# Correlation waits for the peak subtraction, the gate product runs a tile ahead, and the search rounds and last sparse blocks move

## The chip, the cores and the metric

One core of a Trainium2 chip runs one program. The metric is the device time of one execution in microseconds (us), median of three runs. The core's engines are TensorE (PE; PEld is its weight load), VectorE (DVE), ScalarE (ACT), GpSimd (POOL) and SyncE (SP), which issues the DMAs. They run their own instruction lists and meet at semaphores.

## The reference, cut to what matters

`x` has 32 rows of 64 positions and 512 columns, so 2048 tokens: 16 tiles of 128 tokens. All arithmetic is in float32.

```python
s = silu(x @ w_gate.T)                     # 2048 x 1376
s[the 688 smallest |s| of each token] = 0  # exactly 688 per token
x = layernorm(x + (s * (x @ w_up.T)) @ w_down.T)
# autocorrelation of Q = x with K = V = context, 8 heads of 64, along the 64 positions:
corr = ifft(fft(q) * conj(fft(k))).real
w, idx = top_k(corr, 8); w = softmax(w)
out = sum_i w[i] * v[min(idx[i] + pos, 63)]
x = layernorm(x + out)
# H = x W + b, plus a low-rank term mixed by a softmax over 8 experts, then layernorm
```

## The kernel before, in words

Each float32 operand of a product is split into a high and a low part (`hi`, `lo`): a cast on ScalarE makes the high part, a subtraction on GpSimd (`low`, L1542) or VectorE the low one, and a product is three matmuls (`three`, L424: high by high, high by low, low by high).

**Phase 1** (`iteration1`, driven by `phase1`, L378) is the gated product with the sparse middle, one tile of tokens an iteration. Iterations 0 to 3 and 14, 15 are written out, 4 to 13 run in a hardware loop of two. The engines' lists are written by hand. In iteration n, TensorE does `gate` (36 matmuls of tile n), `count_far` (a 1x1 product for tile n-1), `up` in three column groups (36 matmuls), and, for tile n-1, `turn_sparse` in three blocks (transposes, L604) and `down` (33 matmuls). ScalarE takes Silu and the magnitudes of tile n (L1352, L1354) and four rounds of `weigh` (L1360), which count how many magnitudes lie under the threshold; VectorE answers each with `search_move` (L906 to L911) and the next `weigh` waits for it. `search_end` (L919 to L932) then takes a last count (L919), sends to TensorE whether a token is far off, and picks the last few values with max8 and match_replace; `exact_search` reads that answer back and normally does nothing; `sparsify` (L979) writes the sparse values. Each transposed block is cast by ScalarE (`copy_st`, L1343, L1346) and its low part made by VectorE (`split_sparse`, L990, L993). `norm1_stats` and `norm1_apply` (L1010 to L1021) are the first layernorm, a tile later. The transposed block, the low part and the next transposes share one PSUM bank, so block r+1 waits until block r is split.

**Phase 2** (`iteration2`, from `phase2`, L388) is the autocorrelation and the expert part: `spectra`, `long_spectra`, `correlation` (L731), `delay_peaks`, `delay_shifts`, `delay_picks` on VectorE (max8, subtraction of the peak L1120, match_replace L1130), the exponentials on ScalarE, the weights `wgt` on GpSimd (L1614, L1617), `turn_weights` (L714), `weight_spectra`, `weight_product` (L1107), `delayed_sum` (L788), then for tile m-3 `norm2_stats` (L1080 to L1085), four small GpSimd instructions (L1589 to L1596), `apply_norm2` on ScalarE (L1423), `turn_x2` (L740) and the products of the expert part. `correlation(m)` waits for `cross_product(m)` (L1098) and for the weights of tile m-1.

Between the phases the first two phase-2 iterations are interleaved with the last tile of phase 1: before, the blocks of tile 15 are turned inside `iteration2` of m = 1 through `beside`.

The buffer `xt` is loaded by SP when the last splitting of it is over; GpSimd's low halves run in the order of its list.

## Time and profile before

| | |
|---|---|
| median of 3 runs | 679.98 us (679.74 to 680.05) |
| profiled execution | 679.43 us, span 677.4 us |
| busy: PE, PEld | 611.6 us (90%), 476.9 us (70%) |
| busy: DVE, ACT, POOL | 492.6 us (73%), 297.4 us (44%), 202.1 us (30%) |
| chain that ended last | PE 67%, POOL 12%, DVE 8%, issue 6%, ACT 5% |
| mean granted clock of TensorE | 0.969 |

The span runs from the first to the last instruction of the profiled execution. A share of busy time is a mean over stages: the chain of waits and the timelines say, stage by stage, which engine the others wait for. The chain is followed back from the last instruction to what released each step.

### The profile page before, as it was taken

The numbers are of one execution on the slowest core, as the hardware profiler recorded it, in microseconds if no ns is written. First come the engines' busy times: TensorE is split into PE (matmuls) and PEld (weight loads), VectorE is DVE, ScalarE is ACT, GpSimd is POOL, SyncE is SP. The second block draws the span as 40 slices with busy tenths as digits, with TensorE's granted clock in tenths as the row PEclk, the third lists the DMA queues.
The fourth block names the chain that finished last, engine by engine and source line by source line (L and its number), as shares of the span: only waits on it lengthen the run. The fifth ranks groups of instructions, "written<-read, shape, count | busy, mean of one in ns | idle before, by whom it ended". The sixth has DMA issues, their size and how long they took to land.

```text
span 677.4 us, 10552 instructions
## 1 busy us (share of the span) xinstructions
PE 611.6 (90%) x3088; PEld 476.9 (70%) x3088; DVE 492.6 (73%) x1390; ACT 297.4 (44%) x505; POOL 202.1 (30%) x264
## 2 busy tenths in 40 slices
PE   6969999999999999999999978689989989978695
PEld 5758888888888888888888856366666656655462
DVE  5877677767767867776776786667877877876476
ACT  5742643453363364345336364235435435423126
POOL 0423001010010100101001033556765765655405
PEclk9988999999999999999999998789999999999888
DMA  8600101101000100000000164423343343230006
GB/s 362 206 0 16 32 1 32 31 1 31 31 0 30 31 31 0 31 31 0 31 31 2 32 179 133 141 75 101 97 115 101 90 113 93 74 82 1 1 0 248
DMA packets 23666, 44.70 MB, mean 66 GB/s; under 512 B 5232, under 2 KB 6128, under 8 KB 23632
## 3 DMA queue, kind: packets, MB, share of 16 engines
q1 hardware_dynamic: 23632, 44.30, 21.3%
q8 instruction: 15, 0.25, 0.1%
q14 instruction: 19, 0.16, 0.1%
HBM read 23.31 MB, written 4.19 MB: 41 GB/s over the span
## 4 chain that ended last, share of the span: by engine, by line
PE 67%; POOL 12%; DVE 8%; issue 6%; ACT 5%; DMA 1%; SPq 0%; ACTq 0%; POOLq 0%; DVEq 0%
PE ps L426 17%; PE ps L428 17%; PE ps L427 17%; PE ps L731 5%; PE ps L604 3%; POOL picked L1614 3%; POOL x1sl L1542 2%; POOL csl L1542 2%; POOL wgt L1617 2%; PE ps L771 2%; DVE tstat L1288 1%; PE ps L563 1%; PE ps L714 1%; POOL x_all L1581 1%; ACT x1sh L1403 1%
## 5 line engine op out<-in xcount | busy, mean ns | idle before, releaser
L1360 ACT ACTIVATE side<-mag,search 128x1376 int8<-128x1376 f32 x64 | 92.5, 1445 | 18.4 <-DVE search L899 13.9
L1352 ACT ACTIVATE s<-ps 128x1376 f32<-128x1376 f32 x16 | 21.1, 1320 | 148.8 <-PE ps L428 146.4
L426 PE MATMUL ps<-wdh,sth 128*128 128x512 f32 (+1 forms) x176 | 72.9, 414 | 0.0
L428 PE MATMUL ps<-wdh,stl 128*128 128x512 f32 (+1 forms) x176 | 70.8, 402 | 0.0
L427 PE MATMUL ps<-wdl,sth 128*128 128x512 f32 (+1 forms) x176 | 70.3, 399 | 0.0
L426 PE MATMUL ps<-wuh,xsh 128*128 128x512 f32 (+1 forms) x168 | 64.6, 385 | 0.0
L428 PE MATMUL ps<-wgh,xsl 128*128 128x512 f32 (+1 forms) x168 | 62.1, 370 | 0.0
L427 PE MATMUL ps<-wgl,xsh 128*128 128x512 f32 (+1 forms) x168 | 62.1, 370 | 0.0
L428 PE MATMUL ps<-wuh,xsl 128*128 128x512 f32 (+1 forms) x168 | 62.1, 370 | 0.0
L427 PE MATMUL ps<-wul,xsh 128*128 128x512 f32 (+1 forms) x168 | 62.1, 370 | 0.0
L426 PE MATMUL ps<-wgh,xsh 128*128 128x512 f32 (+1 forms) x168 | 62.1, 369 | 0.0
L1542 POOL TENSOR_TENSOR xsl<-x_all,xsh 128x512 fp32r<-128x512 f32 x15 | 19.4, 1294 | 138.9 <-ACT xsh L1328 138.9
L731 PEld LDWEIGHTS ps<-ic,cross 128*128 128x128 f32 x256 | 32.9, 208 | 39.3 <-issue 33.7
L731 PE MATMUL ps<-ic,cross 128*128 128x128 f32 x256 | 35.4, 296 | 26.4 <-POOL wgt L1617 21.0
L1537 POOL TENSOR_TENSOR rstd<-mv,presets 128x1 f32<-128x1 f32 x16 | 3.0, 190 | 184.4 <-DVE mv L1015 184.4
L990 DVE TENSOR_TENSOR stl<-ps,sth 128x512 fp32r<-128x512 f32 (+1 forms) x48 | 28.9, 602 | 29.1 <-ACT sth L1343 19.6
L1343 ACT CAST sth<-ps 128x512 fp32r<-128x512 f32 (+1 forms) x48 | 24.7, 515 | 47.5 <-PE ps L604 47.4
L1429 ACT CAST wtsh<-ps 128x512 fp32r<-128x512 f32 x16 | 9.4, 586 | 80.2 <-PE ps L714 80.2
L1107 DVE TENSOR_TENSOR spec<-vhat,ps 128x1024 f32<-128x1024 f32 x32 | 37.5, 1212 | 2.7 <-PE ps L435 2.7
L428 PEld LDWEIGHTS ps<-wdh,stl 128*128 128x128 f32 (+1 forms) x176 | 33.6, 191 | 8.0
L427 PEld LDWEIGHTS ps<-wdl,sth 128*128 128x128 f32 (+1 forms) x176 | 33.8, 192 | 7.1
L426 PEld LDWEIGHTS ps<-wdh,sth 128*128 128x128 f32 (+1 forms) x176 | 33.7, 191 | 6.6
(226 smaller groups left out, 1547.5 us busy)
## 6 DMA issues: line engine op xcount, KB each, us to landing
vhat<-vhat SPq DMA_DIRECT2D x32, 256.0 KB, 3.7
x_all<-xT_dram SPq DMA_DIRECT2D x16, 256.0 KB, 2.8
x_all<-x_dram SPq DMA_DIRECT2D x16, 256.0 KB, 2.7
cx<-ctx_in_dram SPq DMA_DIRECT2D x16, 256.0 KB, 2.9
khat<-vhat SPq DMA_DIRECT2D x32, 128.0 KB, 2.0
khat<-vhat SPq DMA_DIRECT2D x64, 64.0 KB, 2.0
out_dram<-tout SPq DMA_DIRECT2D x16, 256.0 KB, 2.1
x_all<-w_gateT_dram SPq DMA_DIRECT2D x4, 688.0 KB, 6.2
```

The source lines that it names most:

```text
L426: nc.tensor.matmul(out_ap, lhsT=a[0], rhs=b[0], start=start, stop=False)
L427: nc.tensor.matmul(out_ap, lhsT=a[0], rhs=b[1], start=False, stop=False)
L428: return nc.tensor.matmul(out_ap, lhsT=a[1], rhs=b[0], start=False, stop=stop)
L604: mm = nc.tensor.transpose(ps_st[0:rows(k), j * P:(j + 1) * P], cand[:, k * P:k * P + rows(k)], ident[:])
L731: mm = nc.tensor.matmul(ps_corr[:, j * P:(j + 1) * P], lhsT=cross[:, 1 - p, h, j * P:(j + 1) * P], rhs=ic[:, h], start=(h == 0), stop=(h = ...
L990: last = nc.vector.tensor_tensor(flat[1], ps_st[:, 0:(full - k0) * P], flat[0].bitcast(F32), ALU.subtract)
L1107: nc.vector.tensor_tensor(spec[:, row], both[:, :, row], ps_w[row].unsqueeze(1).to_broadcast([P, 2, D]), ALU.mult).then_inc(spec_ready, 1)
L1343: last = nc.scalar.copy(st[0][:, k0:full].rearrange("p k t -> p (k t)"), ps_st[:, 0:(full - k0) * P])
L1352: nc.scalar.activation(s[:, p], ps_gate[:, 0:I], ACT.Silu).then_inc(silu_done, 1)
L1360: nc.scalar.activation(side[:], mag[:, p], ACT.Sign, bias=thr[:], scale=-1.0, accum_out=balance[:]).then_inc(balanced, 1)
L1542: return nc.gpsimd.tensor_tensor(out_ap, raw, hi.bitcast(F32), ALU.subtract)
L1614: nc.gpsimd.tensor_tensor(flat[0], flat[1], flat[0], ALU.subtract).then_inc(kept_exps, 1)
```

## The change

The gate product of tile n+1 is done in iteration n, between `up` and the transposes; its input has a split of its own (`xg`, in the buffers of the sparse blocks), so each tile is split twice. `silu` and `magnitude` of tile n+1 run at the end of iteration n. On VectorE, `search_start` follows `search_end` directly, the moves are spread over the layernorm, the exact search, `sparsify` and `times_up`, the last count (`search_count`) is taken at the end of the same iteration, and `split_sparse` follows it. Iteration 15 has an order of its own (`soon`). Tile 15's blocks are turned ahead of `iteration2` of m = 1, and `correlation` waits for the peak subtraction of tile m-1 (the tenth step of `delay_step`) in place of its weights. The residual is loaded a tile later.

```diff
     def load_tile(n):
-        wait(sp, xt_lo, n)
+        wait(sp, xs_lo, n)
         sp.dma_start(xt, xT[n]).then_inc(xt_in, 16)
-        load_residual(n - 2)
+        if not isinstance(n, int) or n >= 3:
+            load_residual(n - 3)
...
+    def count_far(n):
+        if isinstance(n, int) and n == 1:
+            pe.wait_ge(preset, 4)
+        pe.wait_ge(far_known, n)
+        nc.tensor.matmul(ps_far, lhsT=far[:], rhs=one_each[:], start=True, stop=True).then_inc(far_counted, 1)
...
+        def gate_next(g):
+            if not a or isinstance(n, int) and n == NT - 1:
                 return
-            pe.wait_ge(xt_hi, n + 1)
-            pe.wait_ge(xt_lo, n + 1)
-            wait(pe, silu_done, n)
-            if isinstance(n, int) and n == 0:
-                first_wide(wg, ps_gate, 0, gate_done)
-            else:
-                for g in range(NG):
-                    wide(wg, ps_gate, g, gate_done)
+            if g == 0:
+                pe.wait_ge(xg_hi, n + 1)
+                pe.wait_ge(xg_lo, n + 1)
+                pe.wait_ge(silu_done, n + 1)
+            wide(xg, wg, ps_gate, g, gate_done)
...
         if isinstance(n, int) and n == NT:
-            count_far()
-            iteration2(*FIRST2[1], beside=turn_first)
+            turn_sparse(0)
+            turn_sparse(1)
+            down(0, 4)
             turn_sparse(2)
-            down(4, KI)
+            iteration2(*FIRST2[1], beside=lambda: down(4, KI))
             return
-        gate()
-        if isinstance(n, int) and n == 1:
-            up(0)
-            up(1)
-            up(2)
-            count_far()
+        late = isinstance(n, int) and n == 1
+        up(0)
+        if c and not late:
+            count_far(n)
+        up(1)
+        if late:
+            count_far(n)
+        up(2)
+        gate_next(0)
+        gate_next(1)
+        if not late:
             turn_sparse(0)
-        else:
-            count_far()
-            up(0)
-            up(1)
+        gate_next(2)
+        if late:
             turn_sparse(0)
-            up(2)
         turn_sparse(1)
         down(0, 4)
         turn_sparse(2)
...
         def correlation():
             pe.wait_ge(crossed, m)
-            wait(pe, wgt_ready, m - 1)
+            if not isinstance(m, int) or m >= 2:
+                pe.wait_ge(delay_step, (m - 2) * DELAY_STEPS + TOPN + 2)
...
         if beside:
-            beside(0)
-            beside(1)
+            beside()
...
+    pe.wait_ge(xs_hi, 1)
+    pe.wait_ge(xs_lo, 1)
+    first_wide(wg, ps_gate, 0, gate_done)
     phase1(pe, iteration1)
+    pe.wait_ge(st_lo, 3 * NT - 3)
+    count_far(NT)
...
+        def search_count():
+            dve.wait_ge(moved, (n + 1) * (len(DAMP) + 1))
+            nc.vector.tensor_scalar(below[:], mag[:, p], thr[:], float(-AIM), ALU.is_le, ALU.add,
+                                    accum_out=miss[:]).then_inc(end_step, 1)
+            dve.wait_ge(end_step, n * END_STEPS + 1)
+            nc.vector.tensor_scalar(far[:], miss[:], miss[:], SLACK2, ALU.mult, ALU.is_gt).then_inc(far_known, 1)
...
         def search_end():
             end = Steps(dve, end_step, t, END_STEPS)
-            dve.wait_ge(moved, (t + 1) * (len(DAMP) + 1))
+            end.k = 1
             wait(dve, st_done, t * 3)
-            end.did(nc.vector.tensor_scalar(below[:], mag_t, thr[:], float(-AIM), ALU.is_le, ALU.add, accum_out=miss[:]))
             end.settle()
...
-        last = isinstance(n, int) and n == NT
-        if c:
+        if isinstance(n, int) and n == NT:
             search_end()
-        if last:
-            iteration2(*FIRST2[0])
-        if d:
             norm1_stats()
-        if c:
             exact_search()
             sparsify()
-        late = a and not (isinstance(n, int) and n == NT - 1)
-        if d and not late:
+            split_sparse(0)
             norm1_apply()
-        if last:
-            iteration2(*FIRST2[1], beside=split_sparse)
+            split_sparse(1)
+            iteration2(*FIRST2[0])
+            split_sparse(2)
+            iteration2(*FIRST2[1])
             return
-        if a:
+        if not a:
+            norm1_stats()
+            norm1_apply()
+            return
+        if isinstance(n, int) and n == 0:
+            split_late(LATE[1])
             search_start()
-        first = isinstance(n, int) and n == 0
-        if first:
-            split_late(LATE[1])
+            split_late(LATE[2])
             search_move(0)
-            split_late(LATE[2])
             search_move(1)
             dve.wait_ge(const_in, 16 * 2)
             dve.wait_ge(exact_in, 16 * 2)
+            times_up(0)
+            times_up(1)
+            times_up(2)
+            search_move(2)
+            search_move(3)
+            search_count()
+            return
+        search_end()
+        search_start()
+        if d:
+            norm1_stats()
+        search_move(0)
+        exact_search()
+        search_move(1)
+        sparsify()
+        search_move(2)
+        soon = isinstance(n, int) and n == NT - 1
+        if soon:
+            split_sparse(0)
         times_up(0)
-        if a and not first:
-            search_move(0)
-        split_sparse(0)
-        times_up(1)
-        if a and not first:
-            search_move(1)
-        split_sparse(1)
-        times_up(2)
-        if a:
-            search_move(2)
+        if not soon:
+            times_up(1)
+            times_up(2)
+        search_move(3)
+        if soon:
+            norm1_apply()
+            split_sparse(1)
+            times_up(1)
+            times_up(2)
+        search_count()
+        if not soon:
+            split_sparse(0)
+            split_sparse(1)
         split_sparse(2)
-        if d and late:
+        if d and not soon:
             norm1_apply()
-        if a:
-            search_move(3)
...
+    def split_x_gate(n):
+        act.wait_ge(xt_in, n * 16 + 16)
+        if isinstance(n, int) and n == 2:
+            act.wait_ge(gate_done, 2 * NG)
+        wait(act, down_done, n - 2)
+        nc.scalar.copy(xg[0], xt).then_inc(xg_hi, 1)
+    def silu(n, p):
+        act.wait_ge(gate_done, n * NG + NG)
+        wait(act, sparse, n - 1)
+        nc.scalar.activation(s[:, p], ps_gate[:, 0:I], ACT.Silu).then_inc(silu_done, 1)
+    def magnitude(n, p):
+        act.wait_ge(silu_done, n + 1)
+        nc.scalar.activation(mag[:, p], s[:, p], ACT.Abs, accum_out=mag_sum[:]).then_inc(mag_done, 1)
...
-            if isinstance(n, int) and n == 1 and r == 1:
-                act.wait_ge(up_done, 2 * NG)
+            if r == 1 and gate_next:
+                act.wait_ge(gate_done, n * NG + 2 * NG)
...
         if isinstance(n, int) and n == NT:
-            iteration2(*FIRST2[1], beside=copy_st)
+            copy_st(0)
+            copy_st(1)
             copy_st(2)
+            iteration2(*FIRST2[1])
             act.wait_ge(ffn_in, 16)
             nc.scalar.copy(wfs[0][:], wf_raw[:]).then_inc(ffn_hi, 1)
             return
+        first = isinstance(n, int) and n == 0
+        if gate_next:
+            split_x_gate(n + 1)
         if a:
-            silu()
             weigh(0)
-        copy_st(0)
+            weights(2 * KD)
+            weigh(1)
+            weights(2 * KD + 1)
+            weigh(2)
+        if not a or isinstance(n, int) and n == NT - 1:
+            copy_st(0)
+        if first:
+            split_x(1)
+            weights(2 * KD + 2)
         if a:
-            if isinstance(n, int) and n == 0:
-                split_x(1)
-            weigh(1)
-        copy_st(1)
-        if a:
-            weights(2 * KD)
-            if not isinstance(n, int) or 0 < n < NT - 1:
-                split_x(n + 1)
-            weigh(2)
-            if isinstance(n, int) and n == NT - 1:
+            weigh(3)
+        if first:
+            weights(2 * KD + 3)
+            silu(1, 1)
+            weights(2 * KD + 4)
+            magnitude(1, 1)
+            weights(2 * KD + 5)
+        elif gate_next:
+            split_x(n + 1)
+            copy_st(0)
+            copy_st(1)
+            silu(n + 1, 1 - p)
+            copy_st(2)
+            magnitude(n + 1, 1 - p)
+        else:
+            copy_st(1)
+            copy_st(2)
...
     def split_x(n):
-        pool.wait_ge(xt_hi, n + 1)
-        if isinstance(n, int) and n == 1:
-            low(xs_second[1], xt, xs_second[0]).then_inc(xt_lo, 1)
-            return
-        wait(pool, up_done, n * NG)
-        low(xs[1][:], xt, xs[0][:]).then_inc(xt_lo, 1)
+        pool.wait_ge(xs_hi, n + 1)
+        low(xs[1][:], xt, xs[0][:]).then_inc(xs_lo, 1)
+    def split_x_gate(n):
+        pool.wait_ge(xg_hi, n)
+        low(xg[1], xt, xg[0]).then_inc(xg_lo, 1)
...
     def iteration1(n, p, a, c, d):
+        gate_next = a and not (isinstance(n, int) and n == NT - 1)
+        if gate_next:
+            split_x_gate(n + 1)
         if d:
             pool.wait_ge(ln1_step, n * LN_STEPS - LN_STEPS)
             wait(pool, x1_ready, n - 2)
             rsqrt(mv, rstd, rstd1_step, n - 2)
-        if a and not (isinstance(n, int) and n + 1 >= NT):
+        if isinstance(n, int) and n == 0:
+            pool.wait_ge(piece_lo, 2 * KD)
+            low_piece(2 * KD)
+            low_piece(2 * KD + 1)
+        if gate_next:
             split_x(n + 1)
-        if isinstance(n, int) and n < len(LOW_SHARES):
-            for j in LOW_SHARES[n]:
-                wait_high(pool, j)
-                (hi, lo), slot_, _ = piece(j)
-                low(lo, slot_, hi).then_inc(down_lo, 1)
+        if isinstance(n, int) and n == 0:
+            low_piece(2 * KD + 2)
+            low_piece(2 * KD + 3)
+        if isinstance(n, int) and n == 1:
+            for j in range(2 * KD + 4, PIECES):
+                low_piece(j)
```

## Rows read from the trace of the kernel before

**Rows 1.** The view of waits: engine, line waited for: us in total, times, longest.
```profile
PE ps L731 <- POOL wgt L1617: 21.0, 14, 3.7
```
**Rows 2.** Busy time by stretch: five engines, then granted clock, DMA share, GB/s.
```profile
60.00:398.70 338.70, 338.70 (x1655) 282.60 (x1653) 244.66 (x603) 153.08 (x227) 30.68 (x44) 1.00 0.09 27
...
454.80:607.90 153.10, 136.39 (x822) 96.89 (x823) 120.75 (x457) 65.39 (x151) 99.27 (x129) 1.00 0.36 98
```
**Rows 3.** Timelines of a phase-2 tile: start, duration, instruction, idle before, its releaser.
```profile
518.69 2.02 PE L731 MATMUL ps<-ic,cross 128*128 128x128 f32 x16 [1.39 <-POOL wgt L1617]
...
522.70 0.65 PE L740 MATMUL ps<-ident,x 128*128 128x128 f32 x4
...
517.62 0.69 DVE L1080 TENSOR_TENSOR x<-ps,x_all 128x512 f32<-128x512 f32 x1 [0.42 <-PE ps L788]
...
524.01 0.69 DVE L1139 TENSOR_TENSOR x2tl<-ps,x2th 128x512 fp32r<-128x512 f32 x1 [0.69 <-ACT x2th L1443]
...
528.81 1.21 DVE L1098 TENSOR_TENSOR cross<-khat,ps 128x1024 f32<-128x1024 f32 x1
...
521.76 0.82 ACT L1423 ACTIVATE x<-x,moves,rstd 128x512 f32<-128x512 f32 x1
...
520.47 0.19 POOL L1596 TENSOR_TENSOR moves<-rstd,moves 128x1 f32<-128x1 f32 x1
```
**Rows 4.** Timeline of TensorE in phase 1: second transposed block, next gate.
```profile
220.82 0.60 PE L604 MATMUL ps<-ident,cand 128*128 128x128 f32 x4
...
229.29 0.40 PE L426 MATMUL ps<-wgh,xsh 128*128 128x512 f32 x1
```
**Rows 5.** Timeline of VectorE over the same tile.
```profile
215.80 0.15 DVE L899 TENSOR_SCALAR search<-search 128x1 f32<-128x1 f32 x1
...
218.20 0.22 DVE L911 SCALAR_TENSOR_TENSOR search<-search 128x1 f32<-128x1 f32 x1
...
225.69 0.53 DVE L1021 TENSOR_SCALAR x_all<-x_all,mv,rstd 128x512 f32 x1
...
227.40 1.65 DVE L919 TENSOR_SCALAR_CACHE_REDUCE below<-mag,search 128x1376 int8<-128x1376 f32 x1
...
229.22 1.58 DVE L924 SCALAR_TENSOR_TENSOR cand<-below,mag 128x1376 f32<-128x1376 int8 x1
...
234.73 0.69 DVE L1010 TENSOR_TENSOR x_all<-x_all,ps 128x512 f32<-128x512 f32 x1 [0.20 <-DVE cand L932]
```
**Rows 6.** Timelines in iteration 15: last weigh, cast, GpSimd's low half, last move.
```profile
394.32 1.45 ACT L1360 ACTIVATE side<-mag,search 128x1376 int8<-128x1376 f32 x1
...
395.76 1.13 ACT L1408 CAST csh<-cx 128x512 fp32r<-128x512 f32 x2
...
396.44 2.92 POOL L1542 TENSOR_TENSOR csl<-cx,csh 128x512 fp32r<-128x512 f32 x2 [1.19 <-ACT csh L1408]
...
396.45 1.30 DVE L911 SCALAR_TENSOR_TENSOR search<-search 128x1 f32<-128x1 f32 x1
```
**Rows 7.** Timelines inside the loop: cast of a tile's input, GpSimd's low half.
```profile
221.94 0.62 ACT L1328 CAST xsh<-x_all 128x512 fp32r<-128x512 f32 x1
...
222.73 1.29 POOL L1542 TENSOR_TENSOR xsl<-x_all,xsh 128x512 fp32r<-128x512 f32 x1 [9.18 <-ACT xsh L1328]
```
**Rows 8.** Timelines of the filling: first low block, second transposed block.
```profile
48.03 0.69 DVE L990 TENSOR_TENSOR stl<-ps,sth 128x512 fp32r<-128x512 f32 x1
...
48.86 1.09 PE L604 MATMUL ps<-ident,cand 128*128 128x128 f32 x4 [1.96 <-DVE stl L990]
```
**Rows 9.** Timelines between the phases: layernorm sum, first block of tile 15, two correlations.
```profile
407.26 0.68 DVE L1010 TENSOR_TENSOR x_all<-x_all,ps 128x512 f32<-128x512 f32 x1
...
412.26 0.96 PE L604 MATMUL ps<-ident,cand 128*128 128x128 f32 x4
...
424.25 1.95 PE L731 MATMUL ps<-ic,cross 128*128 128x128 f32 x16
...
440.80 3.41 PE L731 MATMUL ps<-ic,cross 128*128 128x128 f32 x16 [3.69 <-POOL wgt L1617]
```

More of the change, by code:

```diff
@@ L71 @@
 EXACT_BITS = 31
-LOW_SHARES = range(2 * KD, 2 * KD + 4), range(2 * KD + 4, PIECES)
 START_STEPS = 1 + 3 * len(DAMP)
@@ L546, in _, with first_wide @@
         def _(pe):
+            def first_wide(w, bank, j, done):
+                for k in range(KD):
+                    wait_high(pe, j + k)
+                    for g in range(NG):
+                        cols = chunk(g)
+                        for half in xs:
+                            nc.tensor.matmul(bank[:, cols], lhsT=half[:, k], rhs=w[0][:, k, cols], start=(k == 0 and half is xs[0]), stop=False)
+                    pe.wait_ge(piece_lo, j + k + 1)
+                    for g in range(NG):
+                        cols = chunk(g)
+                        mm = nc.tensor.matmul(bank[:, cols], lhsT=xs[0][:, k], rhs=w[1][:, k, cols], start=False, stop=(k == KD - 1))
+                        if k == KD - 1:
+                            mm.then_inc(done, 1)
@@ L552, in wide @@
                     for k in range(KD):
-                        mm = three(bank[:, cols], [h[:, k] for h in xs_n], [h[:, k, cols] for h in w], k == 0, k == KD - 1)
+                        mm = three(bank[:, cols], [h[:, k] for h in x_in], [h[:, k, cols] for h in w], k == 0, k == KD - 1)
                     mm.then_inc(done, 1)
-                def first_wide(w, bank, j, done):
-                    for k in range(KD):
-                        wait_high(pe, j + k)
-                        for g in range(NG):
-                            cols = chunk(g)
-                            for half in xs:
-                                nc.tensor.matmul(bank[:, cols], lhsT=half[:, k], rhs=w[0][:, k, cols], start=(k == 0 and half is xs[0]), stop=False)
-                        pe.wait_ge(piece_lo, j + k + 1)
-                        for g in range(NG):
-                            cols = chunk(g)
-                            mm = nc.tensor.matmul(bank[:, cols], lhsT=xs[0][:, k], rhs=w[1][:, k, cols], start=False, stop=(k == KD - 1))
-                            if k == KD - 1:
-                                mm.then_inc(done, 1)
@@ L1347, in copy_st @@
                     last.then_inc(st_hi, 1)
-                def silu():
-                    act.wait_ge(gate_done, n * NG + NG)
-                    wait(act, sparse, n - 1)
-                    nc.scalar.activation(s[:, p], ps_gate[:, 0:I], ACT.Silu).then_inc(silu_done, 1)
-                    act.wait_ge(silu_done, n + 1)
-                    nc.scalar.activation(mag[:, p], s[:, p], ACT.Abs, accum_out=mag_sum[:]).then_inc(mag_done, 1)
                 def weigh(k):
@@ L1392, in iteration1 @@
                         split_x1(0, 0)
-                copy_st(2)
-                if a:
-                    weights(2 * KD + 1)
-                    weigh(3)
-                    weights(*range(2 * KD + 2, PIECES))
             def split_x1(m, p):
@@ L1497, in _ @@
                 high(j)
+            silu(0, 0)
+            magnitude(0, 0)
             phase1(act, iteration1)
```

64 lines of the change are left out of this document (24 added, 40 removed).

## The prediction

> **What bounds the kernel now.** I read the busy time by stretch first, then the view of waits, then the timelines of one tile in each phase. The reader is to see two different machines. From 60.0 to 398.7 us TensorE is busy for 338.70 of 338.70 us at full clock [rows 2]: fourteen tiles of phase 1, 24.19 us each, and nothing but fewer matmuls would shorten them. From 454.8 to 607.9 us it is busy 136.39 of 153.10 us [rows 2]; this is twelve tiles of phase 2, 12.76 us each, with an idle time in front of every correlation, 21.0 us over 14 of them, put down to GpSimd's `wgt` [rows 1]. Between, from 398.7 to 454.8 us, the phases overlap badly, and before 60 us the pipeline fills. So each part of the change has to be judged by what it does in its own stretch.
>
> **Correlation's wait.** Correlation(m) no longer waits for the weights of tile m-1 but for the peak subtraction, which lies some 6 us earlier on VectorE; what it then meets is cross_product(m) and its own place on TensorE. In a tile the cross product ends at 517.20 (the start and length of the next one, 528.81 and 1.21, less a period of 12.8) and the correlation starts at 518.69 [rows 3]: 1.39 us of idle go. The weights are still awaited, by turn_weights behind the correlation, whose 2.02 us now cover them. What is late next is the second layernorm. Its loop starts with the sum at 517.62; the last small GpSimd instruction ends at 520.47 + 0.19 = 520.66, 3.04 us on; ScalarE's normalisation takes 0.82 [rows 3], so with 0.1 us for the two hand-overs turn_x2 could start 4.0 us after the sum. It starts at 522.70, 5.08 us after, because ScalarE's list holds the cast of the turned weights ahead of the normalisation, and those weights hang behind the correlation and the wait. Taking the wait away frees that cast by 1.4 us, so the normalisation starts when GpSimd is done: turn_x2 comes 1.08 us earlier, and from turn_x2 to the next sum TensorE runs without a gap. The period falls by 1.08, to about 11.7 us. The other loops hold: VectorE's split of x2 (524.01) moves by the same 1.08, the cross product follows it by 4.80 us without idle time, so it ends at 530.02 - 1.08 = 528.94, a little ahead of TensorE; and GpSimd, which closed the old loop, has lost the 2.02 us of the correlation from its loop, which leaves 10.8 us. No gain at all would be 12.76 a tile, all the idle gone 136.39/12 = 11.37. I take 11.7, worked out from the chain: twelve tiles give 13.0 us (0 to 16.7). The tiles at the two ends (m = 4 and 16) give their own wait, about the mean of the other thirteen, (21.0 - 3.69)/13 = 1.3 us each: 2.6. The correlation of m = 3 waited 3.69 us behind a long split of W on GpSimd [rows 9]. The weights come no earlier, but the correlation, 3.41 us at a low clock, goes in front of them. Between the steady 1.08 and 3.4 I take 2.8, since GpSimd's small instructions still follow the weights. Phase 2 gives 18.4 us.
>
> **Phase 1, steady.** TensorE's matmuls are the same ones. What is new is a loop with VectorE in it. In the order before, the first low block of a tile came after one move; now it stands behind four moves and the count, and TensorE's second transposed block waits for it. Cost of the loop: low block to transposes 0.83 [rows 8]; from there to the end of norm1_apply 225.69 + 0.53 - 220.82 = 5.40 [rows 4, 5]; search_end 5.51 (229.22 to 234.73); from search_start to the first L911 2.40; three further rounds, each 0.22 for L911, 0.12 until ScalarE starts, 2.13 from the start of `weigh` to the next L911 (394.32 to 396.45), 2.47 in all [rows 5, 6]; L911 and its hand-over 0.26, the count 1.82 (227.40 to 229.22). Sum 23.63 us. The layernorm sums, the exact search, sparsify and times_up lie inside the rounds, in gaps of about 1.7 us; each just fits. So VectorE's loop is 0.56 us shorter than TensorE's 24.19: no gain, and no loss while that margin holds. A loop's back edge, or a move that meets the layernorm's small GpSimd instructions, can take up to about 0.4 of it. The other moved steps have cover: the second split of the input (one cast of 0.62 and one low half of 1.29 [rows 7]) starts when `down` ends and has all of `up`, 7.5 us, before gate needs it; Silu, now between two casts, ends long before the third block is turned; the load of xT waits for one split as before and the residual, a tile later, still lands some 2 us ahead of its sum. The gate's length, 7.5 us, is half of what is left of 24.19 after `down` and its transposes (229.29 - 220.82 = 8.47 [rows 4]).
>
> The thin place is the last move. Its `weigh` is now followed at once by the cast of the next input, and GpSimd makes the low half of that. In iteration 15 of the kernel before the same sequence stands: `weigh` 394.32, cast 395.76, GpSimd 396.44, L911 396.45, and that L911 took 1.30 us where others take 0.22 [rows 5, 6]: it ended with GpSimd's first piece. So a lost race costs 1.08 us, 0.52 beyond the margin. In the unrolled iterations I count it as lost (two or three tiles, 1.2 us). Inside the loop GpSimd starts 0.17 us after the cast's end (221.94 + 0.62 to 222.73 [rows 7]) against 0.06 in iteration 15, so L911 should be first there by about 0.1 us; I take that as won. The Trainium skill states for this pair (SBUF — State Buffer, Who interferes with whom) that a VectorE instruction with two SBUF inputs and a GpSimd instruction that reads SBUF exclude each other for a whole instruction, the first to issue winning. The 1.30 us agrees. By that rule L911 is exposed in every tile, which is the first rival below.
>
> **The filling.** One gate product, 7.5 us, fills TensorE's wait for tile 0. But the first low block moves too. Before, transposes 1 start at 48.86 after 1.96 idle and 1.09 of transposes 0 [rows 8], so these started at 45.8; ahead of them exact search and sparsify took 5.0 less 1.65 of layernorm (407.26 to 412.26 [rows 9]), so search_end ended near 42.3. Now search_start stands there, and 11.9 + 1.1 (a lost race) + 0.83 us later come transposes 1, at 56.1: 7.2 later, with 7.5 us of gate done. Gain 0.3 (from -1 to +3); with the stalls above phase 1 comes out 0.9 late, `up` of tile 15 at 382.9 in place of 398.7 - 24.19 + 7.5 = 382.0.
>
> **Between the phases.** In iteration 15 no gate covers VectorE. Its search_end of tile 14 starts 3.07 us before that `up` (8.47 - 5.40), so search_start is at +2.4; four moves with the split of block 0 in between end at +12.9, norm1_apply, a split, two times_up and the count at +17.0, the last split and that of the DFT matrices at +18. search_end of tile 15, 5.5 us and up to 1.3 of waiting for GpSimd's context halves, ends at +24.3, layernorm, exact search and sparsify take 5.0 as before: its first block is turned at +29.3 = 412.2, as before (412.26 [rows 9]). From there to the correlation of m = 2 took 12.0 us. The last blocks now have the first correlation and spectra, 2.7 us (2.02 and three matmuls), on their path; these were done while the sparse values were awaited. More at a low clock, less if that overlaps: 1.5 to 5, I take 2.7. On GpSimd the weights of the first tile now stand ahead of the last layernorm's small instructions: 0.5. Cost 3.1, the lateness of phase 1 included.
>
> **Sum.** 679.43 us of the profiled execution, less 18.4, plus 3.1, is 664.1; the median lies 0.55 above that execution, so 664.7 us.
>
> **The rivals.** (1) The last move loses the race in the loop too, on all ten tiles: VectorE's loop is 24.71 us, 25.1 with back edges, TensorE idles 0.5 to 0.9 a tile: 5 to 9 us, about 671.5. For it: the 0.01 us of rows 6; against it: the 0.17 of rows 7. (2) In phase 2 the cross product takes the place of the weights: if anything on VectorE comes 0.5 us later, correlation waits for `crossed`, 12.2 us a tile, about 671. Against it: VectorE is busy 120.75/12 = 10.1 of the 12.76 us [rows 2]. (3) The moves come sooner in the filling (the last splits of `up` are no longer held behind them) and the gap closes there and between the phases: 4 to 5 us more, 659.5. (4) Slower than before: GpSimd's other low half, that of the gate's input, also catches VectorE, at L930 between max8 and match_replace. It starts about 9.3 us after transposes 1 (8.47 and a cast), L930 some 3.4 into search_end, 8.8 after them, so 0.5 us of lateness is enough; it costs 1.3 to 1.8, with the last move 2.6 a tile, VectorE's loop is 26.2, and 2.0 us over 13 tiles is 26: 690. It decides from 25.4 us of loop on, where 15.3/13 = 1.2 us a tile eats the gain. (5) The correlation goes nowhere because `crossed` is as late as the weights: no change. Rows 3 speak against it: 517.20 against 518.69.
>
> **How the numbers follow.** Forecast 0.56 (661.5 to 667.5), (1) 0.22, (2) 0.08, (3) 0.08, (4) 0.05, (5) 0.01. The range takes in (1), (2) and (3) as far as their middles: 659.5 to 673. 0.2% (1.4 us, about what can be told from no change): faster 0.94, within 0.01, slower 0.05.
>
> **What would show it.** Phase 1: no idle of TensorE between 70 and 380 us, and L911 at 0.22 in the loop; a wait for the low block of 0.5 us a tile and an L911 of 1.3 show (1), a long L930 (4). Phase 2: correlations 11.7 us apart, none waiting for `wgt`, turn_x2 waiting for ScalarE; a wait for `crossed` shows (2). Between the phases: tile 15's first block near 412 and the correlation of m = 2 near 427. The prediction is wrong if phase 1 stalls by more than 1 us a tile or the phase-2 period stays above 12.3 us.

## The result, and the profile after

The changed kernel takes 675.05 us (median of four runs, 673.37 to 675.18) against 680.0 beside it: ratio 0.992, 95% interval 0.9905 to 0.9939. It is 0.8% faster, by 5 us in place of the 15.3 forecast, and outside the range. The profiled execution (673.37 us, span 671.1) is the fastest of the four; the others' spans are 672.8 to 673.0.

The same points were read from the timelines of every run: the second transposed block of tile 0, 1 and 13 ("block 1"), the first of tile 15 ("block 0"), and the correlations of m = 2, 4 and 16 ("corr"). In us:

| run | to block 1 of tile 0 | to tile 1 | to tile 13 | to block 0 of tile 15 | to corr 2 | to corr 4 | to corr 16 | to the end |
|---|---|---|---|---|---|---|---|---|
| before | 48.9 | 26.8 | 290.2 | 46.3 | 12.0 | 30.5 | 153.1 | 69.5 |
| forecast | 56.1 | 26.8 | 291.5 | 37.8 | 14.7 | 26.9 | 138.8 | 69.5 |
| after | 57.4 | 26.5 | 295.8 | 38.1 | 16.3 | 28.6 | 138.9 | 69.5 |
| e1, cast later | 56.9 | 26.3 | 291.0 | 37.3 | 17.2 | 29.1 | 138.8 | 71.5 |
| e2, wait alone | 50.3 | 25.5 | 290.2 | 46.1 | 11.8 | 29.2 | 138.9 | 71.1 |
| e3, old wait | 57.4 | 25.9 | 295.6 | 38.1 | 17.9 | 30.9 | 153.2 | 69.4 |
| e4, low half held | 55.9 | 25.6 | 291.0 | 37.3 | 16.8 | 28.9 | 138.9 | 71.2 |
| e5, e4 and old interleaving | 55.7 | 26.7 | 291.0 | 42.9 | 11.7 | 29.3 | 139.0 | 71.2 |
| e6, e4 and early split of W | 55.8 | 26.8 | 291.0 | 37.8 | 17.2 | 23.4 | 138.9 | 69.6 |
| e8, e2 and early split of W | 48.8 | 26.8 | 290.2 | 46.3 | 12.0 | 24.2 | 139.0 | 69.6 |
| e9, second wait back | 56.8 | 26.1 | 291.1 | 37.3 | 17.0 | 29.0 | 138.8 | 71.2 |
| e12, e6 without idle time | 56.1 | 26.4 | 291.0 | 37.3 | 14.1 | 23.3 | 139.0 | 69.6 |

The forecast's row is its own sums (291.5 holds the 1.2 us of stalls, 26.9 the 0.5 of GpSimd). Phase 2 did what was said. Phase 1 did not: twelve tiles took 295.8 us in place of 290.2.

Busy time by stretch, changed kernel: the columns are those of rows 2.

```profile
100.00:350.00 250.00, 247.58 (x1196) 204.00 (x1195) 185.73 (x447) 117.46 (x173) 33.36 (x40) 1.00 0.07 21
460.00:590.00 130.00, 129.37 (x775) 90.04 (x771) 111.44 (x421) 64.86 (x146) 94.26 (x121) 1.00 0.40 109
417.70:425.60 7.90, 6.34 (x23) 5.07 (x24) 2.98 (x5) 1.17 (x2) 0.00 (x0) 0.60 0.44 134
```

In [rows 2] phase 1 had no idle time and phase 2 had 16.7 us of it; now TensorE idles 2.4 of 250 us in phase 1 and 0.6 of 130 in phase 2. The third line is the stretch from tile 15's first block to the first correlation, where the mean granted clock was 0.60.

The view of waits, TensorE:

```profile
PE ps L613 <- DVE stl L998: 11.9, 13, 6.2
...
PE ps L712 <- POOL wgt L1670: 4.1, 2, 2.7
```

The wait of [rows 1], 21.0 us for `wgt`, is gone from the correlation (now L730). In front of turn_weights (L712) stand 4.1 us: 1.4 that were there before, at the last tile, and 2.7 that are new, at m = 3. New in the loop is a wait of the transposes (L613) for VectorE's low block (L998).

The timelines of one tile in the loop, ScalarE, GpSimd, VectorE and TensorE together:

```profile
225.69 1.44 ACT L1388 ACTIVATE side<-mag,search 128x1376 int8<-128x1376 f32 x1 [0.93 <-DVE search L916]
...
227.13 0.61 ACT L1345 CAST xsh<-x_all 128x512 fp32r<-128x512 f32 x1
...
227.82 1.29 POOL L1583 TENSOR_TENSOR xsl<-x_all,xsh 128x512 fp32r<-128x512 f32 x1 [6.97 <-ACT xsh L1345]
...
227.82 1.30 DVE L916 SCALAR_TENSOR_TENSOR search<-search 128x1 f32<-128x1 f32 x1
...
231.85 0.63 PE L613 MATMUL ps<-ident,cand 128*128 128x128 f32 x4 [0.30 <-DVE stl L998]
```

The last move (L916) and GpSimd's low half (L1583) start in the same hundredth and end together: the 1.30 us of [rows 6], now inside the loop. From the cast's end to GpSimd's start it is 0.08 us; in the kernel before it was 0.17 [rows 7]. Behind that, VectorE's low block is late and TensorE waits. The loop's tiles follow each other at 24.67 to 24.77 us, by the starts of these transposes.

Between the phases, TensorE's timeline; the last line answers to 607.92, the start of the last correlation in the kernel before:

```profile
417.77 1.12 PE L613 MATMUL ps<-ident,cand 128*128 128x128 f32 x4 [4.41 <-DVE cand L987]
420.38 1.09 PE L613 MATMUL ps<-ident,cand 128*128 128x128 f32 x4 [1.49 <-DVE stl L998]
...
421.69 0.63 PE L428 MATMUL ps<-wdl,sth 128*128 128x512 f32 x1
...
434.04 2.05 PE L730 MATMUL ps<-ic,cross 128*128 128x128 f32 x16
...
445.55 2.05 PE L730 MATMUL ps<-ic,cross 128*128 128x128 f32 x16
...
450.28 0.66 PE L712 MATMUL ps<-ident,wgt 128*128 128x128 f32 x4 [2.68 <-POOL wgt L1670]
...
452.73 1.11 PE L739 MATMUL ps<-ident,x 128*128 128x128 f32 x4 [0.96 <-ACT x L1466]
...
462.62 2.05 PE L730 MATMUL ps<-ic,cross 128*128 128x128 f32 x16
...
601.56 2.05 PE L730 MATMUL ps<-ic,cross 128*128 128x128 f32 x16
```

Two things stand here that [rows 9] did not have: matmuls of `down` at 0.63 us (0.40 at the full clock), and 2.68 us of waiting for `wgt` behind the correlation of m = 3, where 3.69 had stood in front of it: the wait has moved one instruction on instead of vanishing.

### The profile page after: what moved, and what is told of

The parts are those of the page before. It is cut to its first block, busy times and chain, and to the rows that moved or that the text cites. A ratio compares the mean times of both kernels' runs of the same rounds, so it can differ in the third digit from the quotient of the medians.

```text
span 671.1 us, 10620 instructions
## 1 busy us (share of the span) xinstructions
PE 617.2 (92%) x3088; PEld 476.4 (71%) x3088; DVE 502.7 (75%) x1390; ACT 310.5 (46%) x520; POOL 222.0 (33%) x279
## 4 chain that ended last, share of the span: by engine, by line
PE 41%; DVE 29%; issue 17%; ACT 5%; POOL 4%; DMA 1%; DVEq 1%; ACTq 0%; SPq 0%; POOLq 0%
PE ps L427 6%; PE ps L429 6%; PE ps L428 6%; PE ps L765 4%; PE ps L787 4%; DVE search L916 4%; PE ps L436 4%; PE ps L730 3%; DVE cand L940 3%; DVE eights L936 3%; DVE cand L932 3%; PE ps L613 2%; ACT side L1388 2%; PE ps L752 2%; PE ps L739 2%
## 5 line engine op out<-in xcount | busy, mean ns | idle before, releaser
L1583 POOL TENSOR_TENSOR stl<-x_all,sth 128x512 fp32r<-128x512 f32 x15 | 20.3, 1352 | 172.6 <-ACT sth L1353 172.6
L998 DVE TENSOR_TENSOR stl<-ps,sth 128x512 fp32r<-128x512 f32 (+1 forms) x48 | 28.8, 601 | 62.9 <-ACT sth L1381 37.5
L429 PE MATMUL ps<-wdh,stl 128*128 128x512 f32 (+1 forms) x176 | 71.5, 406 | 0.0
L428 PE MATMUL ps<-wdl,sth 128*128 128x512 f32 (+1 forms) x176 | 71.2, 405 | 0.0
L427 PE MATMUL ps<-wuh,xsh 128*128 128x512 f32 (+1 forms) x180 | 68.2, 379 | 0.4 <-POOL xsl L1583 0.4
L427 PE MATMUL ps<-wgh,sth 128*128 128x512 f32 (+1 forms) x180 | 68.1, 379 | 0.0
L428 PE MATMUL ps<-wgl,sth 128*128 128x512 f32 (+1 forms) x180 | 66.9, 372 | 0.0
L429 PE MATMUL ps<-wuh,xsl 128*128 128x512 f32 (+1 forms) x180 | 66.7, 371 | 0.0
L429 PE MATMUL ps<-wgh,stl 128*128 128x512 f32 (+1 forms) x180 | 66.6, 370 | 0.0
L428 PE MATMUL ps<-wul,xsh 128*128 128x512 f32 (+1 forms) x180 | 66.5, 370 | 0.0
L1583 POOL TENSOR_TENSOR xsl<-x_all,xsh 128x512 fp32r<-128x512 f32 x16 | 20.6, 1286 | 106.4 <-ACT xsh L1345 106.4
L613 PE MATMUL ps<-ident,cand 128*128 128x128 f32 (+1 forms) x176 | 28.9, 286 | 19.1 <-DVE stl L998 11.9
L613 PEld LDWEIGHTS ps<-ident,cand 128*128 128x128 f32 (+1 forms) x176 | 21.4, 144 | 27.7 <-issue 17.5
L427 PEld LDWEIGHTS ps<-wuh,xsh 128*128 128x128 f32 x180 | 33.7, 187 | 6.5 <-issue 0.7
L730 PEld LDWEIGHTS ps<-ic,cross 128*128 128x128 f32 x256 | 29.8, 191 | 11.9 <-issue 7.7
```

Of the source, the lines that this page charges most:

```text
L427: nc.tensor.matmul(out_ap, lhsT=a[0], rhs=b[0], start=start, stop=False)
L428: nc.tensor.matmul(out_ap, lhsT=a[0], rhs=b[1], start=False, stop=False)
L429: return nc.tensor.matmul(out_ap, lhsT=a[1], rhs=b[0], start=False, stop=stop)
L613: mm = nc.tensor.transpose(ps_st[0:rows(k), j * P:(j + 1) * P], cand[:, k * P:k * P + rows(k)], ident[:])
L730: mm = nc.tensor.matmul(ps_corr[:, j * P:(j + 1) * P], lhsT=cross[:, 1 - p, h, j * P:(j + 1) * P], rhs=ic[:, h], start=(h == 0), stop=(h = ...
L998: last = nc.vector.tensor_tensor(flat[1], ps_st[:, 0:(full - k0) * P], flat[0].bitcast(F32), ALU.subtract)
```

## The experiments

**The two halves of the change apart.** e2 is the kernel before with one edit, e3 the changed kernel with the same edit undone.

```diff
                     pe.wait_ge(crossed, m)
-                    wait(pe, wgt_ready, m - 1)
+                    if not isinstance(m, int) or m >= 2:
+                        pe.wait_ge(delay_step, (m - 2) * DELAY_STEPS + TOPN + 2)
```

> The kernel before with correlation's wait alone moved to the peak subtraction; phase 1 and the transition as they were. Theory (the gain of phase 2 belongs to the wait alone): correlations of m = 4 to 16 lie 138.9 us apart in place of 153.1, another 2 us between m = 2 and m = 4, time 680.0 - 14.2 - 2.0 = 663.8 (662 to 666). Rival (phase 2 gains only together with the other order between the phases): a period over 12 us, 668 or more.

> The changed kernel with the old wait of correlation for the weights of tile m-1; all else as changed. Theory (phase 1 and the transition lose what phase 2 gains): 675.05 + 14.2 + 2.0 = 691 (689 to 693), about 11 us slower than the kernel before, and the two halves add up with the run of the wait alone. Rival (the halves do not add): under 685.

Measured: e2 665.07 us, ratio 0.9775 [0.9752, 0.9797]; e3 691.0, ratio 1.0168 [1.0149, 1.0187]. Both came as the theory had them. TensorE's timeline of e2 has the 138.9 us of phase 2 without anything else of the change:

```profile
423.87 1.95 PE L732 MATMUL ps<-ic,cross 128*128 128x128 f32 x16
...
453.04 2.05 PE L732 MATMUL ps<-ic,cross 128*128 128x128 f32 x16
...
591.95 2.05 PE L732 MATMUL ps<-ic,cross 128*128 128x128 f32 x16
```

So one wait of the change is worth 14 to 16 us (679.4 to 665.07, 691.0 to 675.05), and the rest of it costs 10 to 12: the changed kernel is 10.0 us over e2, e3 11.6 over the kernel before.

**Who loses the race, and why.** e1 moves ScalarE's cast, e4 holds GpSimd's low half back, e9 puts one wait back that the change had taken out of GpSimd's list.

```diff
@@ e1: ScalarE, from iteration 2 on @@
-                    split_x(n + 1)
+                    early = isinstance(n, int) and n == 1
+                    if early:
+                        split_x(n + 1)
                     copy_st(0)
                     copy_st(1)
+                    if not early:
+                        split_x(n + 1)
                     silu(n + 1, 1 - p)
@@ e4: GpSimd, split_x @@
                 pool.wait_ge(xs_hi, n + 1)
+                if not isinstance(n, int) or n >= 2:
+                    pool.wait_ge(far_known, n)
@@ e9: GpSimd, split_x @@
                 pool.wait_ge(xs_hi, n + 1)
+                wait(pool, up_done, n * NG)
                 low(xs[1][:], xt, xs[0][:]).then_inc(xs_lo, 1)
```

> The changed kernel with one step moved: inside the loop and after it ScalarE casts the next tile's input for `up` behind the second cast of a sparse block, so that GpSimd's low half falls into a time in which VectorE waits. Theory (the last move loses a race to GpSimd's low half, 1.08 us a tile): the last move takes 0.22 us, a tile of phase 1 takes 24.19 us again in place of 24.65, and the time is 5.5 us under the changed kernel's 675.05: 669.5 (668.5 to 670.5). Rival (VectorE's loop is longer than TensorE's by its own length, back edges and small instructions counted): the move is short, but a tile still takes 24.4 to 24.7 us, 672 to 675.

> The changed kernel with one wait added on GpSimd: its low half of the next tile's input waits until VectorE has taken the last count. The cast stays where it was. Theory (the race): the last move takes 0.22 us in the loop and in iteration 1, a tile takes 24.19 us, 6.5 us under 675.05: 668.5 (667.5 to 670). Rival 1 (VectorE's loop is too long by itself): a tile still takes 24.4 to 24.7. Rival 2 (the low half now meets VectorE's splits of the sparse blocks): the first split takes up to 1.3 us, a tile about 24.5, 673.

> The changed kernel with one line put back in GpSimd's low half of the next tile's input: the second wait, for the `up` product of the tile, which stood between the wait for the cast and the subtraction in the kernel before, and which has long been met when it is reached (ScalarE's cast waits for the same). Theory (the loop's race was lost because the change took this wait away: in the kernel before GpSimd started 0.17 us after the cast's end, in the changed one 0.08): GpSimd starts about 0.1 us later, VectorE's last move is first and takes 0.22 us, a tile takes 24.25 us in place of 24.65, time 675.05 less 4.8 to 5.3: 670 (669 to 671). Rival (the 0.1 us lies elsewhere, in the loop's other instructions): the last move still takes 1.30 us, a tile 24.65, 675.

Measured: e1 669.78 us, 0.985 [0.9833, 0.9867]; e4 666.53 (663.8 to 668.55, a wide spread), 0.9801 [0.9768, 0.9834]; e9 670.6, 0.9876 [0.986, 0.9893]. e4 lies under its range; in its trace no move from tile 1 on takes longer than 0.22 us, in the written-out iterations either. In all three a tile of the loop takes 24.25 us. All moves together (VectorE, 100 to 375 us; count, then total and mean in ns), first the changed kernel, then e9:

```profile
L916 DVE SCALAR_TENSOR_TENSOR search<-search 128x1 f32<-128x1 f32 x45 | 21.8, 484 | 1.6
```

```profile
L916 DVE SCALAR_TENSOR_TENSOR search<-search 128x1 f32<-128x1 f32 x46 | 12.3, 267 | 1.6
```

45 moves at 0.22 us would be 9.9: 11.9 us too much, eleven lost races at 1.08. In e9 two are left, at 103.14 and 369.92 us, both in written-out iterations. Its timeline in the loop, ScalarE, VectorE and GpSimd:

```profile
224.18 0.61 ACT L1345 CAST xsh<-x_all 128x512 fp32r<-128x512 f32 x1
...
224.87 0.22 DVE L916 SCALAR_TENSOR_TENSOR search<-search 128x1 f32<-128x1 f32 x1
...
224.95 1.30 POOL L1583 TENSOR_TENSOR xsl<-x_all,xsh 128x512 fp32r<-128x512 f32 x1 [7.05 <-ACT xsh L1345]
```

A second wait, already met, puts GpSimd's start 0.16 us behind the cast's end (224.79) in place of 0.08, and the move, at 0.08, is first. That the move itself pushed GpSimd back is excluded by [rows 7]: there the delay is 0.17 with two waits and no move near. In the written-out iterations, where the wait is for a constant, GpSimd still starts at 0.08 and the race is lost, as the prediction had counted it there. That settles the race and its price: the twelve tiles take 291.1 us in place of 295.8. The 0.06 us that remain over 24.19 stay in every run with the new order of TensorE; their cause was not looked for.

**The order between the phases.** e5 is e4 with the interleaving of the kernel before (VectorE's part):

```diff
                     search_end()
+                    iteration2(*FIRST2[0])
                     norm1_stats()
                     exact_search()
                     sparsify()
-                    split_sparse(0)
                     norm1_apply()
-                    split_sparse(1)
-                    iteration2(*FIRST2[0])
-                    split_sparse(2)
-                    iteration2(*FIRST2[1])
+                    iteration2(*FIRST2[1], beside=split_sparse)
```

> The kernel with GpSimd's low half held until the count (its run: 666.53 us), and between the phases the old interleaving again: the first cross product ahead of tile 15's layernorm and sparse values, the first correlation and spectra ahead of tile 15's first block, the blocks inside the iteration of m = 1. Theory (the blocks put in front cost TensorE the first correlation, the spectra and a low clock behind its idle time): tile 15's first block about 1.2 us later (411.0 in place of 409.8, one cross product), then 11.8 us to the correlation of m = 2 in place of 16.8, which comes at 422.8 in place of 426.5; time 662.7 (661 to 664). Rival (the order is of no weight, as the same work stands between the same two points): correlation of m = 2 at 425.5 or later, 665.5 or more.

Measured: 666.75 us, 0.9795 [0.9773, 0.9816], level with e4's 666.53. The theory was half right: 11.7 us to corr 2 as expected, but tile 15's first block came 5.6 us later against tile 13 (42.9 for 37.3), not 1.2. VectorE's and TensorE's timelines of e5 show why:

```profile
410.45 1.22 DVE L1124 TENSOR_TENSOR cross<-khat,ps 128x1024 f32<-128x1024 f32 x1 [4.52 <-DMA khat<-vhat]
...
411.73 3.79 PE L733 MATMUL ps<-ic,cross 128*128 128x128 f32 x16 [5.46 <-DVE cross L1124]
...
416.30 0.66 PE L613 MATMUL ps<-ident,cand 128*128 128x128 f32 x4
```

The first cross product waits 4.52 us for a transfer, and on VectorE everything queues behind it. Putting the sparse blocks in front of it gains those 5.6 us, and the correlation and spectra, no longer done in the shadow of that wait, with the lower clock take 5.1 back. This part of the change is neutral, and e7 against e6 (below) agrees.

**The split of W.** In e6 (on e4) and e8 (on e2) GpSimd's low half of W leaves the place in front of m = 2's weights:

```diff
-                if isinstance(m, int) and m == 2:
-                    pool.wait_ge(ffn_hi, 1)
-                    low(wfs[1][:], wf_raw[:], wfs[0][:]).then_inc(ffn_lo, 1)
...
             nc.gpsimd.memset(minus_one[:], -1.0).then_inc(preset, 1)
+            pool.wait_ge(ffn_hi, 1)
+            for k in range(KD):
+                last = low(wfs[1][:, k], wf_raw[:, k], wfs[0][:, k])
+            last.then_inc(ffn_lo, 1)
             phase2(pool, iteration2)
```

> The kernel with the held low half (666.53 us), and GpSimd's low half of W, 4.5 us in one instruction between m = 2's context and its weights, cut into four pieces and put ahead of the iteration of m = 2, where GpSimd had been idle for 4 us. Theory (since correlation no longer waits, this split stands in front of turn_weights of m = 3, and the wait has only moved there): from the correlation of m = 3 to that of m = 4 14.0 to 14.6 us in place of 17.2, time 663.5 (662.5 to 664.5). Rival (what is late next, the normalisation of x2, holds the correlation of m = 4 where it was): over 16.5 us, 666 or more.

> The kernel before with correlation's wait moved (its run: 665.07 us) and GpSimd's split of W ahead of m = 2 in four pieces; phase 1 as before. Theory: from the correlation of m = 3 to that of m = 4 about 14.3 us in place of 17.3, time 662.0 (661 to 663.5). If phase 1 in the changed order is worth something once the race is gone, the run with all three is ahead of this one by its 2.4 us at tile 15's first block; if not, the two are level.

> Both: held low half, old interleaving between the phases, GpSimd's split of W ahead of m = 2 in four pieces. Theory (the three costs are apart): 666.5 - 3.8 - 3.0 = 659.7 (658.5 to 661.5). Rival (interleaving and split cover each other, as both end in the same wait): no better than the better of the two alone.

Measured: e6 662.14 us, 0.9735 [0.9718, 0.9751]; e8 659.16, 0.969 [0.9673, 0.9707]; e7 (e5 and this edit) 662.63, 0.9749 [0.9733, 0.9765], level with e6 as its rival had it: the gain it expected of e5's order does not exist. e8 lies under its range. GpSimd and TensorE in e6:

```profile
431.65 4.98 POOL L1583 TENSOR_TENSOR wfsl<-wf_raw,wfsh 128x512 fp32r<-128x512 f32 x4 [0.30 <-ACT wfsh L1402]
...
440.53 2.05 PE L730 MATMUL ps<-ic,cross 128*128 128x128 f32 x16
...
442.42 0.60 PE L712 MATMUL ps<-ident,wgt 128*128 128x128 f32 x4
...
451.97 2.05 PE L730 MATMUL ps<-ic,cross 128*128 128x128 f32 x16
```

No wait is left in front of turn_weights, and the correlations of m = 3 and 4 lie 11.44 us apart in place of 17.07 in the changed kernel: a steady tile. That is twice what was expected, since the matmuls behind no longer run at the lower clock (0.63 and 0.79 us before, 0.40 and 0.50 now). Moving the split and cutting it in four were not tried apart. e8 is faster than e6 by 3.0 us: even without the race, the new order does not pay. e6 reaches tile 15's first block 0.7 us sooner (411.41 against 412.14) and takes 5.2 us longer from there to corr 2 (17.2 for 12.0).

**The clock between the phases.** Three runs on e6. e10 puts the first cross product directly behind `sparsify` (shown) and the first correlation between the first two blocks on TensorE; e11 and e12 fill TensorE's idle time with matmuls whose results nobody reads.

```diff
@@ e10: VectorE @@
                     sparsify()
+                    iteration2(*FIRST2[0])
                     split_sparse(0)
                     norm1_apply()
-                    split_sparse(1)
-                    iteration2(*FIRST2[0])
-                    split_sparse(2)
-                    iteration2(*FIRST2[1])
+                    iteration2(*FIRST2[1], beside=split_sparse)
@@ e12: TensorE; 9 in place of 17 in e11; in e12 5 more between the first two blocks @@
             iteration2(*FIRST2[0])
+            for k in range(17):
+                nc.tensor.matmul(ps_sum, lhsT=dfts[0][:, 0], rhs=x1s[0][:, 0], start=True, stop=True)
             iteration1(*LAST1[0])
```

> The run with the held low half and the early split of W (662.14 us), with the first cross product put directly behind tile 15's sparse values, where VectorE waits 1.8 us for the cast of the first block, the first correlation and spectra between the first two blocks on TensorE, and the second and third split between the steps of the peaks. Theory (the first correlation is then done while TensorE waits for the first split, and VectorE's peaks while TensorE does `down`): 14 to 14.5 us from tile 15's first block to the correlation of m = 2 in place of 16.8 to 17.2, time 659.5 (658.5 to 661). Rival (VectorE's peaks, picks and splits are now the chain, or the correlation at a low clock pushes the second block out): 16.5 us or more, 662 or more.

> The run with the held low half and the early split of W (662.14 us), with nine matmuls of 128x512 added, whose results nobody reads, in TensorE's idle time ahead of tile 15's first block (3.7 us). Theory (TensorE's clock falls in `down` of tile 15 because TensorE idled ahead of it): the first matmuls of `down` take 0.40 us in place of 0.63, from tile 15's first block to the correlation of m = 2 15.3 us in place of 16.8 to 17.2, time 660.7 (660 to 661.5). Rival (the clock falls whatever stands there): no gain, or up to 1 us lost where the nine run past the idle time: 662 to 663.

> The run with the held low half and the early split of W (662.14 us), with 17 matmuls of 128x512 in TensorE's idle time ahead of tile 15's first block and 5 between its first and second block, whose results nobody reads. With nine of them TensorE still idled 2.15 and 1.49 us and the first matmuls of `down` still took 0.63 us. Theory (it is the idle time ahead of `down` that costs the clock): with almost none left the first matmuls of `down` take 0.40 us, from tile 15's first block to the correlation of m = 2 15.2 to 15.6 us in place of 16.7 to 17.2, time 660.5. Rival (the clock there depends on something else): 0.63 us again, no gain: 661.5 to 662.5.

Measured: e10 660.27 us, 0.9721 [0.9705, 0.9737]; e11 661.78, 0.9749 [0.9721, 0.9776]; e12 659.24, 0.9698 [0.9681, 0.9714]. e10's correlation was moved but slow (412.13, 3.78 us), the way to corr 2 is 16.5 us: the rival's figure, though the time lies in the theory's range. In e11 the idle time in front was cut to 2.15 us. The first block then ran at the full clock (0.66 us for e6's 1.12; granted clock 1.00 from 410.2 to 411.0 us), but the second, behind 1.49 us more, and most of `down` did not (0.50 from 412.35 to 416.0); 16.7 us to corr 2 for 17.2, and the same time within the spread. TensorE's timeline of e11:

```profile
410.20 0.66 PE L613 MATMUL ps<-ident,cand 128*128 128x128 f32 x4 [2.15 <-DVE cand L989]
412.35 1.09 PE L613 MATMUL ps<-ident,cand 128*128 128x128 f32 x4 [1.49 <-DVE stl L1000]
...
413.66 0.63 PE L428 MATMUL ps<-wdl,sth 128*128 128x512 f32 x1
```

In e12 almost none is left; its timeline, and its stretch from the first block to the first correlation:

```profile
410.84 0.66 PE L613 MATMUL ps<-ident,cand 128*128 128x128 f32 x4 [0.33 <-DVE cand L991]
...
413.00 0.63 PE L613 MATMUL ps<-ident,cand 128*128 128x128 f32 x4 [0.34 <-DVE stl L1002]
...
413.70 0.41 PE L428 MATMUL ps<-wdl,sth 128*128 128x512 f32 x1
...
410.80:416.60 5.80, 5.42 (x28) 4.29 (x29) 2.97 (x4) 1.17 (x2) 0.00 (x0) 1.00 0.56 171
```

The granted clock is 1.00 (2.4 GHz) where the changed kernel had 0.60, the same matmul takes 0.41 us, and the way to corr 2 is 14.1 us in place of 17.2. So it is the idle time in front of `down`, ahead of the first block and between the two, that lowers the clock, and 22 useless matmuls gain 2.9 us. The Trainium skill (TensorE: Matmul & The Clock Gate, Why this matters for your kernels) advises against idle gaps between bursts of matmuls; e12 agrees, with 1.00 for 0.60. e8 and e12, at 659.2 us, beat both kernels by 16 and 21 us.

## Why the prediction was wrong

**The step that failed: the last move's race, "I take that as won".** The sum of VectorE's loop was right. 23.63 us without a lost race left TensorE the bound, as e1, e4 and e9 show (24.25); with one it was to be 24.71, and the changed kernel's loop takes 24.72; its terms, read in that tile, lie within 0.05 us of those summed. Wrong was the 0.17 us between the cast's end and GpSimd's start. I read it in the list of before, where the low half stood behind two waits, and the diff takes the second one out of that list. Of a race decided by 0.1 us I had counted the instructions' durations and not the instruction that the change removes; e9 puts it back, and the race is won in the loop. Measured 4.7 us over twelve tiles (295.8 against e9's 291.1) where the forecast had 1.2; the other 0.8 is the 0.06 a tile. Rival 1 named the mechanism and its price; its 671.5 us lacked what follows.

The move 0.08 us ahead takes 0.22 us (e9); in the same hundredth as GpSimd's half it takes 1.30. The Trainium skill's rule (SBUF — State Buffer, Who interferes with whom) is that issue order decides who blocks, and these two agree on VectorE's side; that GpSimd's half is delayed in its turn does not show (1.30 us in e9, 1.29 in the changed kernel). A step decided by 0.1 us was open and not won, and rival 1 deserved more than its 0.22.

The prediction also let a move be held by the layernorm's small GpSimd instructions. It was not: in every tile of the loop the first move starts while one of them runs, and takes 0.22 us. VectorE and GpSimd, changed kernel:

```profile
220.43 0.22 DVE L916 SCALAR_TENSOR_TENSOR search<-search 128x1 f32<-128x1 f32 x1
...
220.31 0.54 POOL L1580 TENSOR_TENSOR rstd<-rstd,presets 128x1 f32<-128x1 f32 x1
```

GpSimd's spans are rough, but by these the exclusion for a whole instruction, as the prediction stated it, does not hold for every GpSimd instruction that reads SBUF; the 128x512 half does hold the move.

**The clock between the phases: mis-sized.** To tile 15's first block the chain was right (38.1 us, forecast 37.8). From there to corr 2 I added 2.7 us for the first correlation and spectra, which took 2.5, at the clock of before; the bounds, 1.5 to 5, did name a low clock, and the measured 4.3 lies in them. But in the kernel before the first correlation stood in that idle time ([rows 9] begin behind it), and `down` ran at the full clock, its matmuls at 0.39 to 0.48 us; after, TensorE idles 4.41 us there and the matmuls run at 0.63: 16.3 us in place of 14.7. e12, with the idle time filled, gives 14.1.

**Behind the correlation of m = 3: mis-sized.** I gave this wait and that of m = 4 4.1 us, less 0.5 for GpSimd; 1.9 came (28.6 for 30.5). The wait of [rows 9] hung on a long GpSimd instruction that the change does not touch; taking it off the correlation moved it in front of turn_weights. "The weights come no earlier" stood in the prediction, and the matmuls between were still counted as gain. e6 shows the size of what hung there: 5.6 us between the correlations of m = 3 and 4.

**The filling** came 1.3 us later than said (57.4 for 56.1): VectorE's search_start stands at 43.91 us in place of 42.3; why was not looked into. The next tile gave 0.3 back.

**Phase 2: the size right, the limit not.** The period fell to 11.58 us (forecast 11.7), 14.2 us from m = 4 to m = 16 where 13.0 and 1.3 had been counted; the weights' wait of [rows 1] is gone from every steady tile, and e2 shows that it needs nothing else of the change. But 11.7 was worked out as the loop of the second layernorm, with turn_x2 waiting for ScalarE. That wait shows twice in those 130 us, 0.3 us each; TensorE is the bound, busy 129.37 of 130. That this loop and TensorE's own work come so close (11.7 and 11.58) made the size right, which is luck. Rival 2 (`crossed`) does not show among TensorE's waits, and rival 4 not in the loop, where L938, the L930 of before, takes 0.17 us in every tile.

**The median** lies 1.7 us above the profiled execution, where 0.55 was counted. The last column of the table has two values, 69.5 and 71.2; TensorE's timelines in the tail, first the changed kernel's profiled execution, then e1:

```profile
644.70 3.96 PE L867 MATMUL ps<-mixt,lime_rows 128*128 128x64 f32 x32 [0.35 <-ACT mixt L1552]
```

```profile
639.87 5.63 PE L867 MATMUL ps<-mixt,lime_rows 128*128 128x64 f32 x32 [0.35 <-ACT mixt L1556]
```

The same 32 matmuls take 3.96 or 5.63 us. That the unprofiled runs of the changed kernel have the longer tail fits their mean clock (0.962 and 0.963 against 0.966) and their spans, but no trace shows it.

The parts of the miss: race 4.3, filling 1.0, clock 1.6, transition 0.3 (block 0 of tile 15), weights 1.7, median 1.1, together 10.0 of the 10.35 us between 664.7 and 675.05. The race alone carries the time out of the range: with it won in the loop, e9 takes 670.6 us, inside.

## What to carry to other kernels

Where two instructions on different engines come within 0.1 us of each other, take the race as open, and read the delays from the list as the change leaves it: a wait taken away there is an instruction taken away, even if it had always been met. A wait is only removed when what it waited for comes earlier or is needed later; follow the late thing to its next reader, and look for the long instruction in front of it. And try each part of a large change alone: here one line was worth 14 us, and the rest cost 10.

## What the runs showed of the hardware

A wait on GpSimd that is already met put the next instruction back by 0.08 us in the loop, where it is for a register's value (0.16 against 0.08 behind the cast), and by nothing that shows where it is for a constant (0.08 at 103.13 us of e9). Small instructions of VectorE are held by GpSimd's halves beyond the moves: a 128x8 TENSOR_SCALAR (L935) takes 1.08 us at 407.76, beside GpSimd's low half of phase 2's first input (406.12 to 408.81), and 0.23 in the loop. GpSimd's 128x1 instruction (L1580, 0.54 us) held no move. And TensorE's granted clock fell from 2.4 to 1.2 GHz across idle times of 2.15 and 1.49 us with one transposed block between them (e11), while 0.33 and 0.34 us left it at 1.00 (e12).
